# Attention with exact top-64: remainders to GpSimd, inverse roots and values' remainders to VectorE

## The chip, the cores and the metric

One core of a Trainium2 chip runs the kernel as one program. The metric is device time in microseconds, the median over executions; shorter is better. Engines are named as the profile does: PE is TensorE, DVE is VectorE, ACT is ScalarE, POOL is GpSimd, SP issues transfers.

## What is computed

x has 32 batches of 256 rows of 128. The weights of both blocks are shared by all batches.

```python
xn = layernorm(x)
q, k, v = heads(xn @ Wq + bq), heads(xn @ Wk + bk), heads(xn @ Wv + bv)   # 16 heads of 8
qn, kn = q / max(|q|, 1e-12), k / max(|k|, 1e-12)
temp = sigmoid(mean_rows(xn) @ Wt + bt) + 0.5
scores = (qn @ kn.T) / temp                      # 256 x 256 for each batch and head
vals, idx = top_k(scores, 64)                    # the 64 largest of each row, exactly
attn = scatter(softmax(vals)) @ v
attn = attn @ Wo + bo
gate = sigmoid(xn @ Wg + bg)
out = x + gate * attn + (1 - gate) * xn + xn @ sign(Wf).T
```

## The kernel before

**Stages.** The work of one batch is cut into stages, and the stages of different batches overlap in a software pipeline. Iteration i (FIRST = -3 to LAST = 36) does the layernorm of batch i+3 ("ln"), projections and norms of i+2 ("front"), the first counts of i ("c0"), later counts of i-1, i-2 and i-3 ("c1", "c2", "c3"), weights and values of i-4 ("f") and the output of i-5 ("back"). Iterations 5 to 28 are a loop on the chip; those before and after are written out.

**Steps.** An iteration has STEPS = 8 steps g, each for two heads. PE computes the scores of that pair for every stage into three PSUM slots of two banks (L629). A row's 64 largest scores are found by a threshold and a count: for c0, c1 and c2 ACT compares the scores with the threshold as a sign mask (`mask_a`, L857), for c3 DVE does (`mask_d`, L1201); PE adds the masks up to counts (L640). A selection of what lies beside the threshold goes by PE (L660, L663) and DVE's MAX8 (`largest`, L1152). For f, ACT takes the exponential of the scores (L935, into `probs` or `expd` by turns), DVE masks it (L1228), ACT rounds it to f16 as `p_hi` (L902), and DVE forms the remainder `p_lo = weights - p_hi` (L1218), 128x1024. In the next step PE multiplies both halves with the values (`values`, L680). So the remainder that DVE forms in step g is that of the weights of step g-1, and PE waits for it on s_plo in step g.

**The turn.** New thresholds come from the counts by a root search for half of the heads at a time. In steps 7 and 3 (TURN = (7, 3)) PE transposes thresholds (L748) and ACT copies them (L931). POOL does the search itself: a chain of small ops (`turn`, L1347), then `send`, which splits a threshold into three bf16 parts and increments s_thr, and `settle`.

**POOL's order in an iteration** is written out: turn(3) with send and settle; normalise(1) (L1330: sums the parts of the values and multiplies them with `rden`); the inverse roots of the norms of q and k (12 ops, L1494 to L1501: a Newton iteration of three rounds, then s_inv); turn(7) with send and settle; rstd of the layernorm (L1511 to L1516); normalise(0); the remainders of the values (L1519 to L1526). The values v are kept in three parts of lower precision: ACT casts part 0 (L951, s_vp1), POOL forms v - part 0, part 1 from it and part 2 from what remains (s_vparts); SP then stores them and ACT may reuse qkvg.

**DVE's order** is written out too: each step has mask_d, `piece(g, 1)` and `piece(g, 2)`, the remainder p_lo, MAX8 for one head, the masking of the weights, piece(g, 3), MAX8 for the other. `piece(g, pos)` deals out parts of the other stages: `front_piece` (norms, `qkn = qkvg * inv` at L1035), `moment_piece` (moments of the scores, L1064 to L1096), `norm_piece`, `back_piece` (L1124 to L1133).

**Waits.** A chained op waits until all earlier ones of its chain are done, or, with `but`, until all but the last few are:

```python
def wait(self, but=0):
    if self.n > but:
        self.eng.wait_ge(self.sem, self.n - but)

def tt(o, a, b, op, but=0):
    chain.wait(but)
    chain.add(pool.tensor_tensor(o, a, b, op))
```

Behind the last iteration an exact pass mends rows that the search left open; the change doesn't touch it.

Of the kernel before, what the change touches and what calls it, by code (L numbers as in the profile page):

```python
# [20 lines left out]
P = 128  # L21
# [45 lines left out]
STEPS = 8  # L67
NU = B * H // P
# [54 lines left out]
def build(nc, x, Wq, bq, Wk, bk, Wv, bv, Wo, bo, Wt, bt, Wg, bg, Wf, same_head, head_pick, out):  # L123
    ctx = ExitStack()
    with ctx:
# [168 lines left out]
        s_norm2 = csig("s_norm2", front())  # L294
# [16 lines left out]
        s_vparts = csig("s_vparts", front())  # L311
# [176 lines left out]
        def _(sp):  # L488
# [30 lines left out]
            def body(i):  # L519
# [311 lines left out]
        def _(act):  # L831
# [15 lines left out]
            def body(i):  # L847
# [49 lines left out]
                for g in range(STEPS):  # L897
# [12 lines left out]
                    if g == 2 and fr:  # L910
                        wait(act, s_vparts, i, 0)
                        wait_full(act, i, g, "x")
                        act.copy(qkvg[:, :, 0:2 * D], px[:, 0:2 * S].rearrange("p (t c) -> p t c", t=T)).then_inc(s_qkvg.sem, 1)
# [28 lines left out]
                    sign(2, g)  # L942
                    if g == 5 and fr:
# [44 lines left out]
        def _(dve):  # L988
# [17 lines left out]
            def body(i):  # L1006
# [4 lines left out]
                r_back = ring(dve, i, -5, RING_V) if bk else None  # L1011
                px = slot[SLOT["x"]]
# [4 lines left out]
                def front_piece(g, pos):  # L1017
# [4 lines left out]
                    if (g, pos) == (2, 5):  # L1022
# [3 lines left out]
                        dve.tensor_scalar(inv[:, :].bitcast(I32), norm2[:, :].bitcast(I32), -0.5, ROOT_BITS, ALU.mult, ALU.add).then_inc(s_norm2.sem, 1)  # L1026
# [70 lines left out]

                def norm_piece(g, pos):
# [96 lines left out]
                for g in range(STEPS):  # L1195
# [14 lines left out]
                    if on("f", i if g else prev(i)):  # L1210
                        gp = (g - 1) % STEPS
                        wait(dve, s_phi, i, g + on("f", prev(i)))

                        if g > 0 and "v" in jobs(i, g - 1):
                            wait_full(dve, i, g - 1, "v")
                        elif g == 0 and (not static(i) or "v" in jobs(i - 1, 7)):
                            wait(dve, full[SLOT["v"]], i, 0)
                        dve.tensor_tensor(p_lo[gp % 2][:, :, :, :].rearrange("p a t s -> p (a t s)"),  # L1218
                                          weights[gp % 2][:, :, :, :].rearrange("p a t s -> p (a t s)"),
                                          p_hi[gp % 2][:, :, :, :].rearrange("p a t s -> p (a t s)"), ALU.subtract).then_inc(s_plo.sem, 1)  # L1220
# [69 lines left out]
        def _(pool):  # L1290
# [21 lines left out]
            def body(i):  # L1312
# [34 lines left out]
                def turn(g):  # L1347
# [121 lines left out]

                if sets_on(i, TURN[1]):  # L1470
# [97 lines left out]
```

## Time and profile before

| | |
|---|---|
| median of 3 runs | 2023.39 us (2022.52 to 2024.62) |
| profiled execution | 2020.38 us |
| its span | 2018.4 us |
| mean granted clock of PE | 0.900 |
| DVE busy | 1672.7 us, 83% of the span |
| PE busy | 1596.0 us, 79% |
| ACT busy | 1525.3 us, 76% |
| POOL busy | 1524.8 us, 76% |
| fill (to about 220 us), steady loop (to about 1640), drain (to about 1905), exact pass | four stretches |

All times of the trace belong to the profiled execution, counted from its span's start. The busy share is an average over the four stretches. In the steady one a round of the loop takes 52.8 us; only there are all stages at work. A timeline row gives the start, the duration and, in brackets, the idle time of the engine ahead of it and what ended it. An operation's duration includes time in which it was held by another engine.

### The profile page before, as it was taken

Reading aid. Unit: us, or ns where it says so; the run is one execution under the profiler, and the core shown is the slowest. Engines: PE = TensorE matmul, PEld = TensorE weight load, DVE = VectorE, ACT = ScalarE, POOL = GpSimd, SP = SyncE. Lnnn points to the kernel's source line nnn. Section 1 sums busy time; section 2 is a strip of 40 time slices with the busy share of each in tenths; the row PEclk is TensorE's granted clock in tenths of the full one; section 3 lists DMA queues with packets and bytes.
Section 4 is the critical chain, followed back from the end, with each engine's and each line's share of the span. In section 5 each row is a group of like instructions: output and inputs, shape, how many; then the busy total and the mean of one; then the engine's idle time right before and its main releaser. Section 6 shows DMA issues by size and latency. Waiting matters only on the chain. (4 is left out here: it accounts for less than half of the span.)

```text
span 2018.4 us, 69773 instructions
## 1 busy us (share of the span) xinstructions
PE 1596.0 (79%) x21949; PEld 1248.1 (62%) x21950; DVE 1672.7 (83%) x3809; ACT 1525.3 (76%) x2198; POOL 1524.8 (76%) x4113
## 2 busy tenths in 40 slices
PE   2467888989998898988889998899998888776322
PEld 1245666767777677767767777677777777654211
DVE  5222799999999999999999999999999999887555
ACT  2255798888888888888888888888888988653310
POOL 5465788888888888888888888888888888785200
PEclk9855999999999999999999999999999999885555
DMA  1211111111111111111111111111111110000010
GB/s 34 79 58 50 57 50 48 52 49 46 52 53 53 53 53 53 53 51 41 50 53 52 48 49 49 49 50 52 43 53 53 53 53 13 9 8 7 13 57 27
DMA packets 87093, 92.18 MB, mean 46 GB/s; under 512 B 7072, under 2 KB 82400, under 8 KB 82400
## 3 DMA queue, kind: packets, MB, share of 16 engines
q1 hardware_dynamic: 85344, 90.02, 13.0%
q8 instruction: 51, 0.84, 0.2%
q10 hardware_dynamic: 1664, 1.05, 0.2%
q14 instruction: 34, 0.28, 0.0%
HBM read 45.95 MB, written 41.16 MB: 43 GB/s over the span
## 5 line engine op out<-in xcount | busy, mean ns | idle before, releaser
L629 PE MATMUL slot<-q_stack,k_stack 128*128 (+1 forms) x5120 | 818.4, 291 | 192.9 <-DVE mask_d L1201 129.0
L857 ACT ACTIVATE mask_a<-slot 128x1024 bf16<-128x1024 f32 x768 | 763.5, 1024 | 109.8 <-PE slot L629 97.1
L629 PEld LDWEIGHTS slot<-q_stack,k_stack 128*128 (+1 forms) x5120 | 485.5, 100 | 420.1 <-issue 179.8
L1152 DVE MAX8 top<-p_sel 128x8 f32<-128x256 f32 x1024 | 387.0, 418 | 49.7 <-issue 43.0
L1201 DVE TENSOR_SCALAR mask_d<-slot 128x1024 bf16<-128x1024 f32 x256 | 310.7, 1214 | 65.2 <-PE slot L629 62.5
L660 PE MATMUL p_sel<-k_stack,q_stack 128*128 (+1 forms) x1024 | 267.8, 285 | 27.8 <-DVE top L1152 23.2
L663 PE MATMUL p_sel<-neg_ident,mask_d 128*128 128x128 bf16 x2048 | 269.4, 228 | 0.0
L640 PE MATMUL p_cnt<-half_bf,mask_a 128*128 128x1 bf16 x6144 | 232.5, 164 | 14.8 <-ACT mask_a L857 14.1
L640 PEld LDWEIGHTS p_cnt<-half_bf,mask_a 128*128 128x128 bf16 x6144 | 216.9, 97 | 27.4 <-ACT mask_a L857 15.8
L663 PEld LDWEIGHTS p_sel<-neg_ident,mask_d 128*128 128x128 bf16 x2048 | 207.0, 101 | 16.9
L680 PE MATMUL slot<-v_parts,p_hi 128*128 (+1 forms) x2048 | 159.4, 178 | 33.4 <-DVE p_lo L1218 18.5
L935 ACT ACTIVATE expd<-slot,scale_now 128x1024 f32<-128x1024 f32 x128 | 142.5, 1113 | 45.7 <-PE slot L629 34.8
L680 PEld LDWEIGHTS slot<-v_parts,p_hi 128*128 128x128 f16 x2048 | 133.3, 97 | 60.3 <-issue 27.9
L1218 DVE TENSOR_TENSOR p_lo<-probs,p_hi 128x1024 f16<-128x1024 f32 x128 | 162.2, 1268 | 2.4 <-ACT p_hi L902 2.3
L1218 DVE TENSOR_TENSOR p_lo<-expd,p_hi 128x1024 f16<-128x1024 f32 x128 | 160.2, 1252 | 1.9 <-ACT p_hi L902 1.9
L935 ACT ACTIVATE probs<-slot,scale_now 128x1024 f32<-128x1024 f32 x128 | 142.9, 1116 | 19.2 <-PE slot L629 18.9
L1228 DVE SCALAR_TENSOR_TENSOR probs<-slot,probs 128x1024 f32<-128x1024 f32 x128 | 154.5, 1207 | 0.3
L1228 DVE SCALAR_TENSOR_TENSOR expd<-slot,expd 128x1024 f32<-128x1024 f32 x128 | 154.1, 1204 | 0.4 <-ACT expd L935 0.4
L680 PE MATMUL slot<-v_parts,p_lo 128*128 (+1 forms) x2048 | 139.4, 175 | 0.0
L902 ACT CAST p_hi<-expd 128x1024 f16<-128x1024 f32 x128 | 134.6, 1051 | 1.5 <-DVE expd L1228 1.5
L902 ACT CAST p_hi<-probs 128x1024 f16<-128x1024 f32 x128 | 134.8, 1053 | 1.1 <-DVE probs L1228 1.1
L660 PEld LDWEIGHTS p_sel<-k_stack,q_stack 128*128 (+1 forms) x1024 | 101.6, 99 | 41.3 <-DVE top L1152 21.4
(254 smaller groups left out, 3257.3 us busy)
## 6 DMA issues: line engine op xcount, KB each, us to landing
k_stack<-parts_scratch SPq DMA_DIRECT2D x32, 576.0 KB
q_stack<-parts_scratch SPq DMA_DIRECT2D x96, 192.0 KB
parts_scratch<-parts SPq DMA_DIRECT2D x64, 192.0 KB, 2.2
value_scratch<-v_parts SPq DMA_DIRECT2D x32, 200.0 KB, 2.1
q_stack<-thrT SPq DMA_DIRECT2D x320, 12.0 KB
x_in<-in_L_attn_x SPq DMA_DIRECT2D x32, 128.0 KB, 2.2
base_scratch<-base_r SPq DMA_DIRECT2D x32, 128.0 KB, 1.8
gate_scratch<-gate_r SPq DMA_DIRECT2D x32, 128.0 KB, 1.7
```

The lines of the kernel that those rows point to most:

```text
L629: mm = pe.matmul(slot[SLOT[st]][:, hh * 512 + kt * S:hh * 512 + (kt + 1) * S], operand(k_stack, st, h, kt * P, P), operand(q_stack, st, h, ...
L640: mm = pe.matmul(p_cnt[:, c:c + 1], mask[:, hh, kt, qt * P:(qt + 1) * P], col, start=(kt == 0), stop=(kt == T - 1))
L660: pe.matmul(p_sel[:, qt * S:(qt + 1) * S], operand(q_stack, "c3", h, qt * P, P), operand(k_stack, "c3", h, 0, S), start=True, stop=False, ...
L663: mm = pe.matmul(p_sel[:, qt * S + kt * P:qt * S + (kt + 1) * P], m[:, hh, kt, qt * P:(qt + 1) * P], neg_ident[:, :], start=False, stop=Tr ...
L680: mm = pe.matmul(slot[SLOT["v"]][:, (hh * T + qt) * VW:(hh * T + qt + 1) * VW], pr[gp % 2][:, hh, kt, qt * P:(qt + 1) * P], v_parts[:, bas ...
L857: act.activation(mask_a[j][:, :, :, :].rearrange("p a t s -> p (a t s)"), slot[SLOT[C[j]]][:, :], ACT.Sign).then_inc(s_mask[j].sem, 1)
L902: act.copy(p_hi[gp % 2][:, :, :, :].rearrange("p a t s -> p (a t s)"), weights[gp % 2][:, :, :, :].rearrange("p a t s -> p (a t s)")).then ...
L935: act.activation(weights[g % 2][:, :, :, :].rearrange("p a t s -> p (a t s)"), slot[SLOT["f"]][:, :], ACT.Exp, scale=scale_now[:, 0:1]).th ...
L1152: ins = dve.max(top8[gp // 4][:, qt, hp, :], p_sel[:, qt * S:(qt + 1) * S])
L1201: dve.tensor_scalar(mask_d[g % 2][:, :, :, :].rearrange("p a t s -> p (a t s)"), slot[SLOT["c3"]][:, :], 0.0, None, ALU.is_ge).then_inc(s_ ...
L1218: dve.tensor_tensor(p_lo[gp % 2][:, :, :, :].rearrange("p a t s -> p (a t s)"), weights[gp % 2][:, :, :, :].rearrange("p a t s -> p (a t s)"),
L1228: dve.scalar_tensor_tensor(out=weights[g % 2][:, :, :, :].rearrange("p a t s -> p (a t s)"), in0=slot[SLOT["f"]][:, :], scalar=0.0, in1=we ...
```

## The change

1. A helper `remainder(eng, i, g)` holds what stood in DVE's step: the waits and the subtraction. BY_POOL = (0, 3, 7) names the steps in which POOL does it. On POOL remainder(0) stands at the very start of the iteration ahead of turn(3), remainder(3) between normalise(1) and turn(7), remainder(7) at the end behind normalise(0). DVE keeps steps 1, 2, 4, 5 and 6.
2. The inverse roots go from 12 POOL ops to 9 chained DVE ops (two of a round's factors in one instruction), three each at (step 3, pos 0), (3, 3) and (3, 4). The semaphore s_norm2 goes.
3. The values' remainders leave POOL. DVE forms v - part 0 at (0, 0) of the next iteration, ACT casts part 1 in step 0 behind its sign masks, DVE forms part 2 at (1, 2). SP's store and ACT's reuse of qkvg wait for that.
4. In the turn the last ops of the search are interleaved, so that fewer of them wait for the one just before.

```diff
+BY_POOL = (0, 3, 7)
...
+        def remainder(eng, i, g):
+
+            if not on("f", i if g else prev(i)):
+                return
+            gp = (g - 1) % STEPS
+            wait(eng, s_phi, i, g + on("f", prev(i)))
+            if g > 0 and "v" in jobs(i, g - 1):
+                wait_full(eng, i, g - 1, "v")
+            elif g == 0 and (not static(i) or "v" in jobs(i - 1, 7)):
+                wait(eng, full[SLOT["v"]], i, 0)
+            eng.tensor_tensor(p_lo[gp % 2][:, :, :, :].rearrange("p a t s -> p (a t s)"),
+                              weights[gp % 2][:, :, :, :].rearrange("p a t s -> p (a t s)"),
+                              p_hi[gp % 2][:, :, :, :].rearrange("p a t s -> p (a t s)"), ALU.subtract).then_inc(s_plo.sem, 1)
...
-                    wait(sp, s_vparts, i, 0)
+                    wait(sp, s_vparts, i, 1)
...
+                    if g == 0 and on("front", prev(i)):
+                        wait(act, s_vrest, i, 1)
+                        act.copy(v_parts[:, bass.ds(ring(act, i, 1, RING_V), 1), :, :, DH:2 * DH].rearrange("p r t h d -> p (r t) h d"),
+                                 v_rest[:, :, :].rearrange("p t (h d) -> p t h d", h=H)).then_inc(s_vp2.sem, 1)
...
+                    if g == 3 and pos in (0, 3, 4):
+                        chain.wait()
+                        chain.add(dve.tensor_tensor(inv_t[:, :], inv[:, :], inv[:, :], ALU.mult))
+                        chain.wait()
+                        chain.add(dve.scalar_tensor_tensor(out=inv_t[:, :], in0=inv_t[:, :], scalar=-0.5, in1=norm2[:, :], op0=ALU.mult, op1=ALU.mult))
+                        chain.wait()
+                        ins = dve.scalar_tensor_tensor(out=inv[:, :], in0=inv_t[:, :], scalar=1.5, in1=inv[:, :], op0=ALU.add, op1=ALU.mult)
...
+                    if (g, pos) == (0, 0):
+                        wait(dve, s_vp1, i, 0)
+                        dve.tensor_tensor(vr, qkvg[:, :, 2 * D:3 * D].rearrange("p t (h d) -> p t h d", h=H), vp(0), ALU.subtract).then_inc(s_vrest.sem, 1)
+                    if (g, pos) == (1, 2):
+                        wait(dve, s_vp2, i, 1)
+                        dve.tensor_tensor(vp(2), vr, vp(1), ALU.subtract).then_inc(s_vparts.sem, 1)
...
+                    if g not in BY_POOL:
+                        remainder(dve, i, g)
...
-                        ts(u_b[:], u_b[:], -1.0, ALU.mult, 2.0, ALU.add)
-                        tt(u_w[:], u_w[:], u_b[:], ALU.mult)
-                    if moving:
-                        tt(u_w[:], u_w[:], elo, ALU.mult)
                         tt(u_ti[:], hi, lo, ALU.subtract, but=1)
+                        ts(u_b[:], u_b[:], -1.0, ALU.mult, 2.0, ALU.add, but=1)
                         tt(u_tn[:], u_e[:], flat(step_r[f][:]), ALU.mult, but=1)
+                        tt(u_w[:], u_w[:], u_b[:], ALU.mult, but=1)
+                        tt(u_in[:], u_e[:], u_e[:], ALU.mult, but=1)
+                        tt(u_w[:], u_w[:], elo, ALU.mult, but=1)
...
+                if 0 in BY_POOL:
+                    remainder(pool, i, 0)
                 if sets_on(i, TURN[1]):
                     wait(pool, s_thrT, i, 0)
                 turn(TURN[1])
...
-                    for k in range(3):
-                        tt(inv_t[:, :], inv[:, :], inv[:, :], ALU.mult)
-                        tt(inv_t[:, :], inv_t[:, :], norm2[:, :], ALU.mult)
-                        ts(inv_t[:, :], inv_t[:, :], -0.5, ALU.mult, 1.5, ALU.add)
-                        if k < 2:
-                            tt(inv[:, :], inv[:, :], inv_t[:, :], ALU.mult)
...
+                for g in (3, 4):
+                    if g in BY_POOL:
+                        remainder(pool, i, g)
...
-                if on("front", i):
-                    r = ring(pool, i, 2, RING_V)
...
-                    wait(pool, s_vp1, i, 1)
-                    tt(vr, qkvg[:, :, 2 * D:3 * D].rearrange("p t (h d) -> p t h d", h=H), vp(0), ALU.subtract)
-                    tt(vp(1), vr, ones_col[:, 0:1].rearrange("p (a b c) -> p a b c", a=1, b=1).broadcast_to([P, T, H, DH]), ALU.mult)
...
+                if 7 in BY_POOL:
+                    remainder(pool, i, 7)
```

What moves is seen in the order of the instructions. POOL, before, in the loop from the end of normalise(1) (`attn`) on:

```order
L1343 TENSOR_TENSOR attn<-av_t,rden 128x2x64 [waits s_pchain]
L1318 TENSOR_TENSOR inv_t<-inv 128x64 [waits s_pchain,s_norm2]
L1318 TENSOR_TENSOR inv_t<-inv_t,norm 128x64 [waits s_pchain]
L1322 TENSOR_SCALAR inv_t<-inv_t 128x64 [waits s_pchain]
L1318 TENSOR_TENSOR inv<-inv,inv_t 128x64 [waits s_pchain]
L1318 TENSOR_TENSOR inv_t<-inv 128x64 [waits s_pchain]
L1318 TENSOR_TENSOR inv_t<-inv_t,norm 128x64 [waits s_pchain]
L1322 TENSOR_SCALAR inv_t<-inv_t 128x64 [waits s_pchain]
L1318 TENSOR_TENSOR inv<-inv,inv_t 128x64 [waits s_pchain]
```

and in the changed kernel at the same place:

```order
L1379 TENSOR_TENSOR attn<-av_t,rden 128x2x64 [waits s_pchain]
L371 REGISTER_ALU
L371 REGISTER_ALU [waits s_phi]
L435 TENSOR_TENSOR p_lo<-expd,p_hi 128x1024 [waits s_full2]
L371 REGISTER_ALU
L1354 TENSOR_TENSOR u_d<-thr,ends 128x2x48 [waits s_pchain,s_cnt,s_thrT]
L1358 TENSOR_SCALAR r_left<-cnt 128x16 [waits s_pchain]
L1358 TENSOR_SCALAR u_e<-cnt 128x48 [waits s_pchain]
```

The roots are gone, and one op of 128x1024 stands between normalise(1) and the next turn, behind a wait for ACT (s_phi) and for the slot of the values.

DVE, before, from the mask of step 0 to the first MAX8 behind it:

```order
L1201 TENSOR_SCALAR mask_d<-slot 128x1024 [waits s_full1]
L369 ISA
L1070 TENSOR_REDUCE mom<-sq 128x32 [waits s_mom]
L1071 TENSOR_TENSOR mean<-mean 128x32
L369 ISA
L369 ISA [waits s_phi]
L1218 TENSOR_TENSOR p_lo<-probs,p_hi 128x1024 [waits s_full2]
L369 REGISTER_ALU
L369 REGISTER_ALU [waits s_thr]
L1149 MEMSET sel_mark 128x1 [waits s_sel]
L1152 MAX top_0<-p_sel 128x8 x2
```

and in the changed kernel:

```order
L1246 TENSOR_SCALAR mask_d<-slot 128x1024 [waits s_full1]
L371 REGISTER_ALU
L1137 ISA [waits s_vp1]
L1137 TENSOR_TENSOR sq<-qkvg,v_parts 128x2x128
L371 ISA
L1102 TENSOR_REDUCE mom<-sq 128x32 [waits s_mom]
L1103 TENSOR_TENSOR mean<-mean 128x32
L371 REGISTER_ALU
L371 REGISTER_ALU [waits s_thr]
L1194 MEMSET sel_mark 128x1 [waits s_sel]
L1197 MAX top_0<-p_sel 128x8 x2
```

The subtraction of the values (named `sq`, whose memory it uses, from `qkvg` and `v_parts`) has come in ahead of the moments, and p_lo has gone from ahead of MAX8.

DVE, before, from the remainder in step 3 to the mask of step 4:

```order
L369 REGISTER_ALU [waits s_phi]
L1218 TENSOR_TENSOR p_lo<-expd,p_hi 128x1024 [waits s_full2]
L369 REGISTER_ALU
L1149 MEMSET sel_mark 128x1 [waits s_sel]
L1152 MAX top_0<-p_sel 128x8 x2
L1228 SCALAR_TENSOR_TENSOR probs<-slot,probs 128x1024 [waits s_exp]
L1149 MEMSET sel_mark 128x1 [waits s_sel]
L1152 MAX top_0<-p_sel 128x8 x2
L1201 TENSOR_SCALAR mask_d<-slot 128x1024 [waits s_full1,s_sel]
```

and in the changed kernel, from the MAX8 in the same step:

```order
L1197 MAX top_0<-p_sel 128x8 x2
L1264 SCALAR_TENSOR_TENSOR probs<-slot,probs 128x1024 [waits s_exp]
L1050 TENSOR_TENSOR inv_t<-inv 128x64 [waits s_dchain]
L1052 SCALAR_TENSOR_TENSOR inv_t<-inv_t,norm 128x64 [waits s_dchain]
L1054 SCALAR_TENSOR_TENSOR inv<-inv_t,inv 128x64 [waits s_dchain]
L1050 TENSOR_TENSOR inv_t<-inv 128x64 [waits s_dchain]
L1052 SCALAR_TENSOR_TENSOR inv_t<-inv_t,norm 128x64 [waits s_dchain]
L1054 SCALAR_TENSOR_TENSOR inv<-inv_t,inv 128x64 [waits s_dchain]
L371 REGISTER_ALU
L1194 MEMSET sel_mark 128x1 [waits s_sel]
L1197 MAX top_0<-p_sel 128x8 x2
L1246 TENSOR_SCALAR mask_d<-slot 128x1024 [waits s_full1,s_sel]
```

Two rounds of the roots (six ops, each waiting for the one before it) stand between the masking of the weights and the second MAX8, ahead of the mask of step 4. The first round stands behind the mask of step 3.

## Rows read from the trace of the kernel before

**Rows 1.** Windows, 740 to 1268 us: busy us of PE, PEld, DVE, ACT, POOL, then PEclk
```profile
740.00:1268.00 528.00, 477.37 (x6791) 373.48 (x6790) 490.35 (x1104) 466.93 (x667) 450.42 (x1211) 0.97 0.15 50
```

**Rows 2.** Waits of the same stretch: us in total, times, longest us
```profile
POOL sq L1318 <- ACT v_parts L951: 32.9, 10, 4.1
PE slot L629 <- DVE mask_d L1201: 30.2, 66, 1.1
...
DVE mask_d L1201 <- PE slot L629: 15.6, 30, 1.0
...
POOL step_r L1318 <- POOL step_r L1318: 3.2, 19, 0.2
```

**Rows 3.** Timeline of DVE, step 3: start us, us, then the operation
```profile
953.25 1.22 DVE L1228 SCALAR_TENSOR_TENSOR probs<-slot,probs 128x1024 f32<-128x1024 f32 x1
...
956.13 1.23 DVE L1201 TENSOR_SCALAR mask_d<-slot 128x1024 bf16<-128x1024 f32 x1 [0.97 <-PE slot L629]
```

**Rows 4.** Timeline of ACT and PE, step 3
```profile
952.10 1.12 ACT L935 ACTIVATE probs<-slot,scale_now 128x1024 f32<-128x1024 f32 x1
...
954.27 0.34 PE L680 MATMUL slot<-v_parts,p_hi 128*128 x2
```

**Rows 5.** Timeline of DVE, step 0 and the start of step 1
```profile
930.23 1.23 DVE L1201 TENSOR_SCALAR mask_d<-slot 128x1024 bf16<-128x1024 f32 x1 [0.44 <-PE slot L629]
...
931.87 0.18 DVE L1071 TENSOR_TENSOR mean<-mean 128x32 f32<-128x32 f32 x1
...
933.25 0.43 DVE L1152 MAX8 top<-p_sel 128x8 f32<-128x256 f32 x1
...
935.96 0.41 DVE L1152 MAX8 top<-p_sel 128x8 f32<-128x256 f32 x1
936.50 1.22 DVE L1201 TENSOR_SCALAR mask_d<-slot 128x1024 bf16<-128x1024 f32 x1
```

**Rows 6.** DVE's costliest groups, 740 to 1268 us: count, busy us, mean ns
```profile
L1218 DVE TENSOR_TENSOR p_lo<-probs,p_hi 128x1024 f16<-128x1024 f32 x40 | 50.5, 1262 | 0.0
```

**Rows 7.** Timeline of POOL, the end of its round and its middle
```profile
926.87 0.45 POOL L1318 TENSOR_TENSOR av_t<-av_s,av 128x128 f32<-128x128 f32 x1
...
929.23 0.69 POOL L1318 TENSOR_TENSOR sq<-qkvg,v_parts 128x256 f32<-128x256 f32 x1 [1.43 <-ACT v_parts L951]
...
932.08 1.31 POOL L1322 TENSOR_SCALAR u_e<-cnt 128x48 f32<-128x48 f32 x1
...
951.39 1.27 POOL L1318 TENSOR_TENSOR inv_t<-inv 128x64 f32<-128x64 f32 x1
...
956.48 0.32 POOL L1501 TENSOR_TENSOR inv<-inv,inv_t 128x64 f32<-128x64 f32 x1
```

**Rows 8.** Timeline of DVE and POOL: a held op, and the same free
```profile
46.47 0.19 DVE L1086 SCALAR_TENSOR_TENSOR mom<-mom,var 128x32 f32<-128x32 f32 x1
46.70 0.19 DVE L1088 SCALAR_TENSOR_TENSOR devz<-mom,dev 128x32 f32<-128x32 f32 x1
...
938.22 0.59 POOL L1318 TENSOR_TENSOR ends<-ends,u_d 128x192 f32<-128x192 f32 x1
...
938.37 0.49 DVE L1088 SCALAR_TENSOR_TENSOR devz<-mom,dev 128x32 f32<-128x32 f32 x1
```

**Rows 9.** Timeline of ACT at the end of step 7
```profile
928.52 0.47 ACT L951 CAST v_parts<-qkvg 128x256 f32 x1
...
930.23 1.05 ACT L902 CAST p_hi<-probs 128x1024 f16<-128x1024 f32 x1
```

**Rows 10.** Timeline of DVE, step 7
```profile
924.90 0.42 DVE L1129 SCALAR_TENSOR_TENSOR res<-gate_r,res 128x256 f32<-128x256 f32 x1
```

**Rows 11.** Timeline of DVE in the fill, iteration -2
```profile
33.30 1.02 DVE L1035 TENSOR_TENSOR qkn<-qkvg,inv 128x256 f32<-128x256 f32 x2 [4.08 <-POOL inv L1501]
```

**Rows 12.** Timeline of POOL and PE in the drain, step 3 of iteration 30
```profile
1687.40 0.41 POOL L1343 TENSOR_TENSOR attn<-av_t,rden 128x128 f32<-128x128 f32 x1
...
1688.23 0.20 PE L680 MATMUL slot<-v_parts,p_hi 128*128 128x25 bf16 x2
```

More of the change, by code:

```diff
@@ L310, in build @@
         s_vp1 = csig("s_vp1", front())
-        s_vparts = csig("s_vparts", front())
+        s_vrest = csig("s_vrest", lambda i: on("front", prev(i)))
+        s_vp2 = csig("s_vp2", lambda i: on("front", prev(i)))
+        s_vparts = csig("s_vparts", lambda i: on("front", prev(i)))
         s_parts = csig("s_parts", front())
@@ L910, in body @@
                     if g == 2 and fr:
-                        wait(act, s_vparts, i, 0)
+                        wait(act, s_vparts, i, on("front", prev(i)))
                         wait_full(act, i, g, "x")
@@ L1011, in body @@
                 r_back = ring(dve, i, -5, RING_V) if bk else None
+                r_last = ring(dve, i, 1, RING_V) if on("front", prev(i)) else None
                 px = slot[SLOT["x"]]
@@ L1025, in front_piece @@
                         chain.wait()
-                        dve.tensor_scalar(inv[:, :].bitcast(I32), norm2[:, :].bitcast(I32), -0.5, ROOT_BITS, ALU.mult, ALU.add).then_inc(s_norm2.sem, 1)
+                        chain.add(dve.tensor_scalar(inv[:, :].bitcast(I32), norm2[:, :].bitcast(I32), -0.5, ROOT_BITS, ALU.mult, ALU.add))
+                    if g == 3 and pos in (0, 3, 4):
[5 more added lines that the diff above has]
+                        ins = dve.scalar_tensor_tensor(out=inv[:, :], in0=inv_t[:, :], scalar=1.5, in1=inv[:, :], op0=ALU.add, op1=ALU.mult)
+                        if pos < 4:
+                            chain.add(ins)
+                        else:
+                            ins.then_inc(s_inv.sem, 1)
                     if (g, pos) == (3, 1):
@@ L1096, in moment_piece, with value_piece @@
                         dve.tensor_scalar(step_next[:, bass.ds(r_t0, 1)].rearrange("p r t h -> p (r t) h"), dev[:], KAPPA, None, ALU.mult).then_inc(s_t0.sem, 1)
+                def value_piece(g, pos):
+                    r = r_last
+                    vp = lambda k: v_parts[:, bass.ds(r, 1), :, :, k * DH:(k + 1) * DH].rearrange("p r t h d -> p (r t) h d")
+                    vr = v_rest[:, :, :].rearrange("p t (h d) -> p t h d", h=H)
+                    if (g, pos) == (0, 0):
[4 more added lines that the diff above has]
+                        dve.tensor_tensor(vp(2), vr, vp(1), ALU.subtract).then_inc(s_vparts.sem, 1)
                 def norm_piece(g, pos):
@@ L1138, in piece @@
                         moment_piece(g, pos)
+                        value_piece(g, pos)
                     if fr:
@@ L1209, in body @@
                     piece(g, 2)
[L1210 to L1220, printed above, removed]
+                    if g not in BY_POOL:
+                        remainder(dve, i, g)
                     if on("c3", i):
```

22 lines of the change are left out of this document (6 added, 16 removed).

## The prediction

> **What bounds the kernel now.** I read first how busy each engine is in a steady stretch of 528 us [rows 1]: DVE for 490.35 us, 93% of it, POOL for 450.42, 85%. DVE is the fullest, but not full. So I asked next for the waits of the same stretch [rows 2]. It holds ten rounds of the loop, since the wait for ACT's cast of the values comes ten times: 52.8 us a round. The reader is to see three things. POOL's one long wait is that one, 32.9 us, 3.3 us a round: it has some room. DVE waits 15.6 us for the PE slots that mask_d reads, in 30 of 80 steps. PE in turn waits 30.2 us for mask_d. DVE and PE thus release one another in a ring, and the question for each operation taken off DVE or laid on it is whether its step is one where DVE waits.
>
> For that I read DVE's timeline in the steps touched. In step 3 it stands idle for 0.97 us, for PE, before the mask_d of step 4 [rows 3]. The masking of the weights in that step starts at 953.25, just after ACT's exponential ended (952.10 + 1.12 = 953.22), and PE does the values at 954.27 [rows 3, 4]. After step 7 the idle time is 0.44 us, before the mask_d at 930.23; the next mask_d stands at 936.50, 0.13 us after the MAX8 ahead of it ended (935.96 + 0.41) [rows 5].
>
> **The change, part by part.** The program makes 27 steady rounds, iterations 3 to 29.
>
> (a) Three remainders leave DVE, 1.25 us each (mean 1.262 in one of the two forms) [rows 6]. In step 3 and step 7 what follows is the masking, and ACT's exponential sets when that starts; in step 0 the MAX8 that follows waits for PE's selection about as long. I take 0 for all three; the other bound is the whole 3.75 us a round.
>
> (b) They go to POOL. The trace has no op of 128x1024 there. From 128x128 (0.45) to 128x256 (0.69) a POOL subtraction or sum grows by 0.24 us [rows 7]; six times that for 768 more makes 2.13 us. In proportion to 0.69 it would be 2.8. I take 2.2, near the first, since the small ops show a fixed part, and keep 2.0 to 2.8. The Trainium skill, GPSIMD Engine Reference, section 3.1, times an fp32 add of 2048 elements at 4497 ns; an estimate of half of that is 2.25 us, and the sum would stay where it is.
>
> (c) Locks. DVE's L1088 took 0.49 us at 938.37, while POOL's update of ends ran from 938.22 for 0.59; both ended together. At 46.70 it took 0.19 [rows 8]. The other way round, POOL's u_e at 932.08 took 1.31 us while DVE's p_lo ran [rows 7]. So DVE ops with two SBUF inputs and POOL ops exclude each other, and 2.2 us is longer than any such lock now. The Trainium skill, SBUF — State Buffer, "Who interferes with whom", has whichever issues first get the shared ports for the whole instruction. These rows agree. By it alone each two-input op of DVE within a moved remainder would wait for its end, and the gain of moving be given back there.
>
> Step 0: the new subtraction of the values takes the place at 931.37, right behind mask_d. DVE gets there before POOL: p_hi ends at 931.28 (930.23 + 1.05), and POOL took 0.24 us to follow ACT at 929.23 (928.52 + 0.47 = 928.99) [rows 7, 9]. POOL then holds the ports from 931.7 to 933.9. L1071, two inputs, now at 931.87 [rows 5], waits until then, and the MAX8 comes at 933.9 instead of 933.25: +0.64, less 0.2 of slack before the next mask_d: **+0.44** (0 to 0.7).
>
> (d) Inverse roots: 12 POOL ops, 951.39 to 956.80 [first and last in rows 7], become 9 chained DVE ops at 0.23 us start to start (46.47 to 46.70) [rows 8]: 2.07 us. Three take the place of p_lo in step 3 and are free. Six stand behind the masking: 1.38 us against 0.97 of slack: **+0.4**. On POOL, the turn whose u_e is at 932.08 starts 2.35 later, loses that op's stall (0.65) and 0.5 by (f), so normalise(1) ends at 952.6 instead of 951.4, and remainder(3) at 954.8. PE wants it at 954.27 [rows 4]. That is the same step and the same slack, so the two don't add; they make its range 0.35 to 0.8.
>
> (e) The values' remainders: one DVE op at step 0 (under (c)), one in step 1, where DVE has no slack: 0.42 us (as L1129 [rows 10]), less 0.07 of overlap: **+0.35**. ACT's copy, 0.47 or less [rows 9], stands behind the sign masks of step 0, where ACT is not what DVE waits for: 0. POOL's wait of 3.3 us and its three ops (2.4) go.
>
> (f) The turn's new order drops three full waits of 0.17 (3.2 us over 19 [rows 2]): 0.5 us a turn, on POOL alone. POOL's round becomes 52.8 - 3.3 - 5.4 - 2.4 + 6.6 - 1.0 = 47.3 us: off the path.
>
> (g) Step 7: remainder(7) follows normalise(0), which starts some 2.5 us earlier than its av_t shows at 926.87 [rows 7] (its turn starts at 954.8 instead of 956.8, and has (f)), so it could start near 925.2. L1129, two inputs, stands at 924.90 [rows 10]. If DVE is first it costs nothing, if POOL is, 1.3 less the slack of 0.44: 0.85. **+0.1** (0 to 0.85).
>
> Steady round: 0.44 + 0.4 + 0.35 + 0.1 = 1.3 us (0.7 to 2.4); x 27 = **+35**.
>
> Fill: DVE waits 4.08 us for iteration -2's roots, until 33.30 [rows 11]. Nine ops at 0.23 in place of this wait save 2.0, and 0.5 goes with the hand-overs: **-2.5**, once; later iterations of the fill wait for DMAs.
>
> Drain: from iteration 30 the steps are short, and POOL is nearly the bound: its normalise(1) ends at 1687.81 and PE takes the step's values at 1688.23 [rows 12]. A remainder in between ends 1.8 us late, and later where the turn was pushed by the one of step 0; of four such iterations some is absorbed: **+5** (0 to 15).
>
> Total 35 - 2.5 + 5 = +37.5 on the profiled execution's 2020.4. The median of the runs is 3.0 us above that execution: 2020.4 + 37.5 + 3.0 = **2061 us**.
>
> **Rivals.** (A) Faster. DVE's total sets the round: it is 93% busy [rows 1], and its idle time before mask_d belongs to the ring and closes when DVE's work shrinks. For it: PE waits for mask_d 66 times [rows 2]. Against: the exponentials of steps 3 and 7 don't move, and the work is added outside those steps. DVE then has 3.75 less and 2.07 + 0.75 more, -0.93 a round, -25; with -2.5 and +5 about 2001 us. (B) Gains and losses offset in the steady rounds to within 0.15 us: about 2024. (C) Slower still: POOL wins the races of steps 0 and 7 in half of the rounds. In step 0 the values' subtraction then waits for the remainder (+0.85 more), in step 7 L1129 does (+0.75 more): 0.8 a round, 2083 us. It decides once POOL starts before 931.4 or 924.9. (D) The remainders do on POOL what is said, but it is longer, 2.8 us: +0.6 in step 0 and in step 3, 32 more in all, 2093.
>
> A round in which locks eat what the moves save is (C) here. The Trainium skill, Perfetto Trace Analysis, "Optimizing Scalar/DVE Operations", says that moving work between these two engines "might not help"; that rule speaks for 2023 or above.
>
> **How the numbers follow.** A measurement of this kernel tells about 0.2% (4 us) from none. My forecast (2045 to 2075) has 0.44, (C) 0.09, (D) 0.05, (A) 0.31, (B) 0.11, of which 0.10 within 0.2% and 0.01 slower. Faster 0.31, same 0.10, slower 0.59. Both signs have weight, so the range runs from (A)'s centre, 2001, to 2084, just past (C): outside lie nearly half of (A) and (D), some 0.18.
>
> **What would show it.** Right: a round of about 54.1 us; p_lo on POOL near 2.2 us; L1071 lasting near 2 us in step 0; in step 3 no idle time of DVE's own before mask_d, or PE's values waiting for POOL's p_lo; a drain where PE waits for POOL. Wrong: a round under 52.8 us with DVE's busy time down by some 25 us, which is (A), or L1129 near 2 us, which is (C).

## The result, and the profile after

The changed kernel takes 2143.26 us (median of 4 runs, 2134.5 to 2147.72), the kernel before beside it 2022.95: a ratio of 1.0599, with an interval of 1.0576 to 1.0621. It is slower, as forecast, but by 120 us where I had 38, far outside the range that ended at 2084.

The page of the changed kernel: the span, and the busy time of each engine with its number of instructions.

```profile
span 2146.0 us, 69685 instructions
PE 1641.7 (77%) x21949; PEld 1279.5 (60%) x21950; DVE 1768.0 (82%) x4065; ACT 1540.3 (72%) x2230; POOL 1482.7 (69%) x3729
...
q8 instruction: 87, 1.43, 0.3%
```

The last line counts packets of program code (packets, MB, share). The kernel before has fewer:

```profile
q8 instruction: 51, 0.84, 0.2%
```

DVE's busy time has gone up by 95 us, though 96 operations of 1.25 us left it. POOL's has gone down. The window of the same stretch as in [rows 1], and its waits (us in total, times, longest):

```profile
740.00:1268.00 528.00, 451.93 (x6248) 352.05 (x6244) 485.61 (x1090) 433.70 (x623) 403.05 (x1009) 0.93 0.14 46
```

```profile
POOL p_lo L435 <- ACT p_hi L918: 52.4, 12, 5.0
...
PE slot L645 <- DVE mask_d L1246: 25.4, 54, 1.2
...
DVE mask_d L1246 <- PE slot L645: 17.2, 22, 4.8
...
PE slot L645 <- DVE temp_w L1063: 14.0, 9, 2.0
```

DVE is 92% busy, against 93% before, but a round now takes 57.9 us. POOL waits more than before, in front of p_lo for ACT, so it is not late: in this stretch PE has no wait for POOL's p_lo at all. But for one of 0.3 us at 290 us, it has such waits only at the end of the program, here 1750 to 2146 us:

```profile
PE slot L696 <- POOL p_lo L435: 20.2, 8, 7.9
```

Together with its waits for DVE's p_lo these are 27 us, against 18.5 at the end of the kernel before.

PE's clock (the column after POOL) fell from 0.97 to 0.93. And there is a wait that [rows 2] do not have: PE for temp_w L1063, nearly once a round, up to 2.0 us.

Where the time went comes from the starts of mask_d, 256 in both timelines, paired by their number. Up to iteration 3 the changed kernel is 0.8 us ahead, at iteration 30 it is 114.9 behind, at the last mask_d 124.3, at the end of the span 127.6. So of the loss 115.7 us lie in the 27 steady rounds, 4.3 us in each, and 12.7 in drain and exact pass. By steps (means over 23 rounds, iterations 5 to 27, of the distance from one mask_d to the next; a step's name is that of the mask that begins it):

| profile | steps 0+1 | step 3 | step 7 | round |
|---|---|---|---|---|
| before | 13.54 | 6.60 | 7.12 | 53.21 |
| changed | 14.37 | 8.95 | 8.46 | 57.87 |

Step 3 is the largest loss. Its timeline in the changed kernel, all engines, start and duration:

```profile
949.53 2.13 POOL L435 TENSOR_TENSOR p_lo<-expd,p_hi 128x1024 f16<-128x1024 f32 x1
949.68 2.05 DVE L1054 SCALAR_TENSOR_TENSOR inv<-inv_t,inv 128x64 f32<-128x64 f32 x1
...
951.66 0.41 DVE L1061 TENSOR_TENSOR base_r<-slot,x_in 128x256 f32 x1
951.99 0.20 DVE L1063 TENSOR_SCALAR temp_w<-slot,bias_t 128x1 f32<-128x1 f32 x1
...
952.45 1.77 PE L645 MATMUL slot<-q_stack,k_stack 128*128 x8 [1.65 <-DVE temp_w L1063]
...
953.40 1.02 ACT L873 ACTIVATE mask_a<-slot 128x1024 bf16<-128x1024 f32 x1 [1.82 <-PE slot L645]
...
956.89 1.22 DVE L1246 TENSOR_SCALAR mask_d<-slot 128x1024 bf16<-128x1024 f32 x1 [0.58 <-PE slot L645]
```

This is the mechanism in step 3. POOL's remainder starts at 949.53. The third operation of the roots, two inputs in SBUF, 0.23 us when free, wants to start 0.15 us later and ends with it, after 2.05. Behind it on DVE stand base_r and temp_w, which read the PSUM slot that PE needs for its next scores. PE waits 1.65 us for temp_w, ACT 1.82 for PE. And PE's clock falls. The windows of that step, with the granted clock as the number behind POOL's:

```profile
949.20:950.80 1.60, 1.54 (x20) 1.15 (x20) 1.53 (x3) 0.71 (x3) 1.60 (x2) 1.00 0.00 0
950.80:952.40 1.60, 0.01 (x1) 0.00 (x0) 1.60 (x5) 0.79 (x1) 0.85 (x1) 1.00 0.03 7
952.40:954.00 1.60, 1.55 (x8) 1.14 (x9) 1.60 (x4) 0.59 (x1) 0.00 (x0) 0.58 0.03 9
954.00:955.60 1.60, 1.60 (x34) 1.46 (x32) 1.31 (x8) 1.29 (x2) 0.00 (x0) 0.50 0.06 15
```

Before the idle time the clock is at 1.00 (2.4 GHz), behind it at 0.50 (1.2 GHz): these eight score matmuls take 1.77 us, those at the same place of step 7, below, 1.04.

The other rounds show how the loss hangs on where POOL's remainder falls. In all 23 of them one operation of the roots is held. In 6 rounds POOL starts 0.3 to 0.6 us after mask_d: the held operation lasts 1.4 to 1.7 us, PE waits 1.1 to 1.4 for temp_w, its clock stays at 1.00, and step 3 takes 7.8 to 8.2 us. In the other 17 POOL starts 0.9 to 1.9 us after it: the held operation lasts 2.0 to 2.1 us, PE waits 1.6 to 2.0, the mean clock of the step is 0.70 to 0.83, and it takes 9.0 to 9.8 us.

Step 7 of the same round, and then its end:

```profile
978.27 2.13 POOL L435 TENSOR_TENSOR p_lo<-expd,p_hi 128x1024 f16<-128x1024 f32 x1
978.30 2.38 DVE L1173 SCALAR_TENSOR_TENSOR res<-gate_r,res 128x256 f32<-128x256 f32 x1
...
979.26 1.04 PE L645 MATMUL slot<-q_stack,k_stack 128*128 x8
...
987.72 1.98 PE L645 MATMUL slot<-q_stack,k_stack 128*128 x8 [4.68 <-issue]
...
988.79 1.23 DVE L1246 TENSOR_SCALAR mask_d<-slot 128x1024 bf16<-128x1024 f32 x1 [4.77 <-PE slot L645]
```

POOL is first by 0.03 us, and L1173, 0.42 us in [rows 10] as L1129, takes 2.38; it is held in all 23 rounds. The wait of 4.68 us behind it is another thing: PE waits for nothing that the profile shows. It comes in 4 of the 23 rounds, always between step 7 and step 0, makes that step 7 about 5 us longer than the others, 20 us in all, and 9 packets of program code (q8) move in the 50 us from there on. The page has 87 such packets, that of the kernel before 51: 36 more, 4 x 9.

Step 0 is as predicted in kind. POOL's remainder starts first, L1103 (L1071 in [rows 5]) is held to its end, and the MAX8 follows:

```profile
928.62 2.13 POOL L435 TENSOR_TENSOR p_lo<-probs,p_hi 128x1024 f16<-128x1024 f32 x1 [5.01 <-ACT p_hi L918]
...
929.17 1.62 DVE L1103 TENSOR_TENSOR mean<-mean 128x32 f32<-128x32 f32 x1
...
930.88 0.43 DVE L1197 MAX8 top<-p_sel 128x8 f32<-128x256 f32 x1
```

### The profile page after: what moved, and what is told of

The parts are those of the page before. It is cut to its first block and busy times, and to the rows that moved or that the text cites. A ratio compares the mean times of both kernels' runs of the same rounds, so it can differ in the third digit from the quotient of the medians.

```text
span 2146.0 us, 69685 instructions
## 1 busy us (share of the span) xinstructions
PE 1641.7 (77%) x21949; PEld 1279.5 (60%) x21950; DVE 1768.0 (82%) x4065; ACT 1540.3 (72%) x2230; POOL 1482.7 (69%) x3729
## 5 line engine op out<-in xcount | busy, mean ns | idle before, releaser
L645 PE MATMUL slot<-q_stack,k_stack 128*128 (+1 forms) x5120 | 852.3, 301 | 241.1 <-DVE mask_d L1246 121.3
L873 ACT ACTIVATE mask_a<-slot 128x1024 bf16<-128x1024 f32 x768 | 767.5, 1024 | 184.4 <-PE slot L645 168.3
L645 PEld LDWEIGHTS slot<-q_stack,k_stack 128*128 (+1 forms) x5120 | 498.8, 103 | 482.0 <-issue 236.6
L676 PE MATMUL p_sel<-k_stack,q_stack 128*128 (+1 forms) x1024 | 278.1, 293 | 58.0 <-DVE top L1197 54.3
L679 PE MATMUL p_sel<-neg_ident,mask_d 128*128 128x128 bf16 x2048 | 280.7, 234 | 0.0
L679 PEld LDWEIGHTS p_sel<-neg_ident,mask_d 128*128 128x128 bf16 x2048 | 213.0, 104 | 20.2
L435 POOL TENSOR_TENSOR p_lo<-probs,p_hi 128x1024 f16<-128x1024 f32 x32 | 69.3, 2165 | 149.8 <-ACT p_hi L918 149.8
L1354 POOL TENSOR_TENSOR u_d<-thr,ends 128x96 f32<-128x96 f32 x68 | 27.2, 400 | 204.3 <-issue 109.4
L435 POOL TENSOR_TENSOR p_lo<-expd,p_hi 128x1024 f16<-128x1024 f32 x64 | 136.2, 2128 | 33.5 <-ACT p_hi L918 17.5
```

The lines of the kernel that those rows point to most:

```text
L435: eng.tensor_tensor(p_lo[gp % 2][:, :, :, :].rearrange("p a t s -> p (a t s)"), weights[gp % 2][:, :, :, :].rearrange("p a t s -> p (a t s)"),
L645: mm = pe.matmul(slot[SLOT[st]][:, hh * 512 + kt * S:hh * 512 + (kt + 1) * S], operand(k_stack, st, h, kt * P, P), operand(q_stack, st, h, ...
L676: pe.matmul(p_sel[:, qt * S:(qt + 1) * S], operand(q_stack, "c3", h, qt * P, P), operand(k_stack, "c3", h, 0, S), start=True, stop=False, ...
L679: mm = pe.matmul(p_sel[:, qt * S + kt * P:qt * S + (kt + 1) * P], m[:, hh, kt, qt * P:(qt + 1) * P], neg_ident[:, :], start=False, stop=Tr ...
L873: act.activation(mask_a[j][:, :, :, :].rearrange("p a t s -> p (a t s)"), slot[SLOT[C[j]]][:, :], ACT.Sign).then_inc(s_mask[j].sem, 1)
```

## The experiments

Three theories are tested. Theory L: the loss is the lock, a DVE operation held for the length of POOL's remainder, with what stands behind it in DVE's order. Theory W (rival A of the prediction turned round): DVE's sum of work sets the round, and the added operations are the loss. Theory P: PE waits for remainders that POOL brings late. All ratios are to the kernel before on the same chip, with 95% intervals; the steps are worked out as above.

**1. How much was there to gain?** The kernel before, with DVE's remainder in steps 0, 3 and 7 over 128 of 1024 elements; the rest of it is left out.

```diff
-                        dve.tensor_tensor(p_lo[gp % 2][:, :, :, :].rearrange("p a t s -> p (a t s)"),
+                        n = 128 if g in (0, 3, 7) else 1024
+                        dve.tensor_tensor(p_lo[gp % 2][:, :, :, :].rearrange("p a t s -> p (a t s)")[:, 0:n],
...
```

> The kernel before, with DVE's remainder of the weights in steps 0, 3 and 7 formed over 128 of the 1024 elements (the rest of it is left out). This takes some 1.0 us off DVE in each of the three steps and adds nothing anywhere, so it is the most that moving them to POOL could bring. Theory L, with my step (a): the exponential of ACT and the selection of PE set what follows, so 0 to 0.3 us a round: 2012 to 2021 us. Theory W (DVE's sum of work sets the round): 27 x 3.1 = 84 us faster, 1937 us.

2020.58 us, ratio 1.0004 (0.9991 to 1.0016). Taking 3 us of work a round off DVE, in the steps the change chose, gives nothing. W is out, and my step (a) held for this kernel. What this run doesn't say is that added operations are free: that is experiment 4.

**2. All remainders on DVE.**

```diff
-BY_POOL = (0, 3, 7)
+BY_POOL = ()
```

> The changed kernel with BY_POOL = (): all remainders of the weights back on DVE; roots, values' remainders and the turn's order as changed. Theory L (lock: a DVE operation with two SBUF inputs that frees something for PE is held for the 2.1 us of POOL's remainder): the held L1054 and L1173 are free again. What stays is DVE's added work, nine root operations and two of the values. In step 3 that is 0.7 us ahead of the remainder and 1.38 behind the masking, less the old slack of 0.97: +1.1; in steps 0 and 1 +0.6 to +0.9. So about +2 us a round, 2070 to 2085 us. Theory W (DVE is the bound by its sum of work, so moving the remainders away did help and the added operations are the loss): slower than the changed kernel by 27 x 3.75 = 100 us, 2240 us.

2056.48 us, 1.0182 (1.0153 to 1.0211): 87 us faster than the changed kernel with more work on DVE. The direction is L's; the size is better than expected. Step 3 lasts 7.49, steps 0+1 14.00.

**3. Short remainders on POOL.** The changed kernel, `n = 128` in place of 1024 in POOL's three; the rest is left out.

> The changed kernel with POOL's three remainders over 128 of the 1024 elements (the rest is left out): about 0.45 us instead of 2.13, at the same places in every queue. Theory L: L1054, L1103 and L1173 fall below 0.8 us, step 3 to at most 7.1, and the whole to 2035 to 2055 us. If the 2.13 us operations were not the cause, it stays near 2143.

2037.44 us, 1.0102 (1.0081 to 1.0123). POOL's remainder in its groups from 740 to 1268 us (count, busy us, mean ns):

```profile
L436 POOL TENSOR_TENSOR p_lo<-expd,p_hi 128x128 f16<-128x128 f32 x20 | 11.1, 554 | 0.0
...
L436 POOL TENSOR_TENSOR p_lo<-probs,p_hi 128x128 f16<-128x128 f32 x10 | 6.2, 618 | 58.7 <-ACT p_hi L919 58.7
```

Step 3 is 6.98 us against 8.95, steps 0+1 13.60 against 14.37, step 7 7.11. Nothing was moved in any queue, only the length of three POOL operations cut, and 106 us went. So the length of POOL's operations is the cause. By itself this would fit P too, as short remainders also come earlier; but PE waits for none of POOL's remainders in the steady rounds of the changed kernel (above), and experiment 8 changes nothing on POOL. P is out for the steady rounds; at the end of the program PE waits some 9 us more for remainders than before, of the 12.7 lost there.

This version is also 19 us faster than that of experiment 2, with 1.0102 against 1.0182, and its step 3 is 6.98 against 7.49. Once the roots stand on DVE, a remainder fewer in step 3 is worth something; in the kernel before it was worth nothing.

**4. The roots alone on DVE**, all else as before:

```diff
+                    if g == 3 and pos in (0, 3, 4):
+                        chain.add(dve.tensor_tensor(inv_t[:, :], inv[:, :], inv[:, :], ALU.mult))
...
-                    wait(pool, s_norm2, i, 1)
-                    for k in range(3):
```

> The kernel before with the inverse roots alone moved to DVE. From the version with all remainders on DVE, whose step 3 is 0.9 us longer: 27 x 0.9 less 2.5 in the fill: 2043 us, with step 3 at 7.5 us and the six chained operations behind the masking seen ahead of the MAX8. If the roots are free in the 0.97 us of slack, 2021.

2052.93 us, 1.0163 (1.0133 to 1.0192), 10 us above what I expected. Step 3 is 7.56 us, 0.96 longer than before. Its timeline of DVE shows the chain of six behind the masking and no idle time before the mask:

```profile
969.83 1.20 DVE L1238 SCALAR_TENSOR_TENSOR probs<-slot,probs 128x1024 f32<-128x1024 f32 x1
970.95 0.21 DVE L1028 TENSOR_TENSOR inv_t<-inv 128x64 f32<-128x64 f32 x1
...
972.24 0.29 DVE L1032 SCALAR_TENSOR_TENSOR inv<-inv_t,inv 128x64 f32<-128x64 f32 x1
972.46 0.42 DVE L1162 MAX8 top<-p_sel 128x8 f32<-128x256 f32 x1
...
973.14 1.20 DVE L1211 TENSOR_SCALAR mask_d<-slot 128x1024 bf16<-128x1024 f32 x1
```

So the roots are nearly all of what the version with all remainders on DVE lost.

**5. The values' remainders alone** off POOL, all else as before (the same lines as point 3 of the change).

> The kernel before with the values' remainders alone moved off POOL. By my term (e) 0.35 us a round, with what the subtraction at step 0 adds: steps 0 and 1 together 0.4 us longer, 13.9 to 14.0 us instead of 13.6, and 27 x 0.4 = 11 us: 2031 us. If the roots account for all that the version with all remainders on DVE lost, it is 2021.

2022.71 us, 1.0007 (0.9993 to 1.0021): nothing that can be told, against the 11 us forecast. Steps 0+1 are 13.66, against 13.54.

**6. The turn's order alone.**

> The kernel before with the new order of the turn's last operations alone. POOL has 3.3 us of room a round, so its operations end earlier and nothing else moves: within 0.2% of 2023 us by every theory, perhaps 2 to 5 us less through the drain, where POOL is nearly the bound. Code fetches of PE in the steady loop, if they come with the turn's order, would show as 5 us rounds.

2017.98 us, 0.9988 (0.9973 to 1.0003): no difference that can be told, as all expected. No version tried beats the kernel before clearly; this one is the nearest.

**7. Which remainder costs?** BY_POOL was set to each single step and each pair, the roots and all else as changed.

> The changed kernel with BY_POOL = (3,): only the remainder in step 3 on POOL. Theory L: the largest lock stays where it was, so step 3 keeps its +2.3 us; steps 0 and 7 lose theirs. If POOL's remainder still meets the roots ahead of base_r: 2023 + 27 x 3.1 = 2107 us, with a DVE operation of the roots near 2 us. Theory W: 27 x 2.5 = 67 us slower than the changed kernel, 2210 us. Theory P (PE waits for remainders that POOL brings late): PE's values in step 3 wait for POOL's p_lo as before, and steps 0 and 7 get cheaper.

> The changed kernel with BY_POOL = (7,). Against the version with all remainders on DVE (2056 us): theory L: L1173 is held near 2.4 us each time by POOL's remainder, and step 7 gets 0.4 us longer, 7.5: 2067 us. Theory P: PE would wait for POOL's p_lo in step 7. Theory W: 27 x 1.25 = 34 us faster, 2022 us.

> The changed kernel with BY_POOL = (0,). The single remainders of steps 3 and 7 cost next to nothing against none on POOL (2059.6 and 2057.2 against 2056.5 us), while all three cost 87 us more. Theory L, as now sharpened: a hold costs by where it falls, and the remainder of step 0 delays POOL's whole round by 2.1 us. Alone it holds L1103 in step 0 by about 1.6 us, so 27 x 0.4 = 11 us more: 2067 us. If remainder 0 is the bad one by itself, it is above 2100.

> The changed kernel with BY_POOL = (0, 3). Theory L: the remainder of step 0 pushes that of step 3 about 1 us into step 3, where it meets the third root operation (L1054) instead of the first, so that base_r, temp_w and with them PE's next scores come 1 us later than with BY_POOL = (3,): step 3 at 8.9 us instead of 7.9, 2059.6 + 27 x (1.0 + 0.4) = 2097 us. If the three simply add up: 2070 us.

> The changed kernel with BY_POOL = (0, 7). Theory L: step 3 is as without a remainder on POOL (7.5 us), step 0 has the held L1103 and step 7 the held L1173, later by 2 us than with (7,) alone and so for its full 2.1 us: 2056 + 27 x (0.4 + 0.4) = 2078 us. PE's code fetches of 5 us, if they hang on POOL's order in step 7 to step 0, show here too.

> The changed kernel with BY_POOL = (3, 7). Theory L with the remainder of step 0 as the one that shifts POOL's round: without it the remainder of step 3 starts 0.5 us after the mask begins, as with (3,) alone, and step 3 stays at 7.9 us; step 7 gets at most 0.4 us longer. 2060 to 2071 us. If it is the mere number of remainders on POOL that costs: near 2110 us, as with (0, 3).

| BY_POOL | us | ratio (interval) | steps 0+1 | step 3 | step 7 |
|---|---|---|---|---|---|
| () | 2056.48 | 1.0182 (1.0153 to 1.0211) | 14.00 | 7.49 | 7.10 |
| (3,) | 2059.59 | 1.0193 (1.0163 to 1.0222) | 13.69 | 7.88 | 7.12 |
| (7,) | 2057.15 | 1.0186 (1.0162 to 1.0211) | 13.90 | 7.49 | 7.19 |
| (0,) | 2081.98 | 1.0296 (1.0271 to 1.0320) | 14.51 | 7.62 | 7.11 |
| (3, 7) | 2061.74 | 1.0192 (1.0175 to 1.0209) | 13.64 | 7.89 | 7.75 |
| (0, 7) | 2088.55 | 1.0336 (1.0313 to 1.0360) | 14.48 | 7.63 | 7.12 |
| (0, 3) | 2117.45 | 1.0487 (1.0453 to 1.0521) | 14.52 | 8.80 | 7.14 |
| (0, 3, 7) | 2143.26 | 1.0599 (1.0576 to 1.0621) | 14.37 | 8.95 | 8.46 |

The costs don't add: 3 and 7 are all but free, alone and together, 0 costs 25 us alone, and 3 costs 35 us more once 0 is there. The last 26 us come with 7: in the changed kernel's rounds without a code fetch step 7 is 7.6 us against 7.14 with (0, 3), 12 us in all, and the fetches add up to 20 in the profile shown, 5 in that of experiment 9. (0,), (0, 7) and (0, 3) came out 15, 10 and 20 us above what I had expected; with (0, 3) step 3 was near its 8.9, but steps 0+1 grew by 0.8 us over (3,) and not by 0.4. (7,) came out 10 us below: L1173 lasts at most 1.50 us there, not 2.4. For (3,) I had expected 2107; it missed because there, without the remainder of step 0, POOL's starts 0.5 us after the mask begins, and not 1.6 as in the round shown of the changed kernel. The timeline of (3,):

```profile
969.14 2.13 POOL L435 TENSOR_TENSOR p_lo<-expd,p_hi 128x1024 f16<-128x1024 f32 x1 [2.07 <-ACT p_hi L918]
...
969.68 1.67 DVE L1050 TENSOR_TENSOR inv_t<-inv 128x64 f32<-128x64 f32 x1
...
972.72 0.54 PE L645 MATMUL slot<-q_stack,k_stack 128*128 x3 [1.25 <-DVE temp_w L1063]
```

and its windows from then on:

```profile
971.40:972.70 1.30, 0.07 (x2) 0.00 (x0) 1.23 (x6) 0.86 (x1) 0.00 (x0) 1.00 0.00 0
972.70:974.20 1.50, 1.48 (x25) 1.22 (x26) 1.50 (x4) 0.77 (x1) 0.00 (x0) 1.00 0.06 16
```

The first 0.5 of POOL's 2.13 us now lie under mask_d, which reads PSUM and is not lengthened (1.21 us at most in 23 rounds); the held operation lasts 1.67 us instead of 2.05. PE waits 1.25 us instead of 1.65, and its clock stays at 1.00. Over the step 3 of 21 rounds the mean granted clock was 0.84 in the changed kernel, 0.87 with (0, 3), 1.00 with (3,). The pair (3, 7), run to tell this from a cost by number, was as L said: 2061.74, and step 3 at 7.89.

For (0, 7) I expected L1173 to be held as in the changed kernel; it was, in 1 of 23 rounds. The timeline of (0, 7):

```profile
1006.86 0.43 DVE L1173 SCALAR_TENSOR_TENSOR res<-gate_r,res 128x256 f32<-128x256 f32 x1
1006.87 2.42 POOL L435 TENSOR_TENSOR p_lo<-expd,p_hi 128x1024 f16<-128x1024 f32 x1
```

Here DVE is first by 0.01 us, and POOL's operation is the one that is lengthened, from 2.13 to 2.42.

**8. What stands behind the held operation.** The first round of the roots moved behind base_r and temp_w:

```diff
-                    if g == 3 and pos in (0, 3, 4):
+                    if g == 3 and pos in (2, 3, 4):
```

> The changed kernel with the first round of the roots at (3, 2), behind base_r and temp_w, instead of at (3, 0) ahead of them. Same work, same locks. Theory L, in its sharper form (the held operation costs because base_r and temp_w, which free PSUM slot 2 for PE's scores, stand behind it): PE's wait for temp_w L1063 of 14 us in ten rounds goes and step 3 falls from 8.9 to about 7 us: 2143 - 27 x 1.8 = 2094 us. Theory W: same work in the same step, no change, 2143. Theory P: no change.

2100.07 us, 1.0386 (1.0355 to 1.0418), 43 us less for the same work and the same lock (here an operation of the roots is held for 2.0 to 2.15 us too, in 18 of 23 rounds). Theory P had no change. Step 3 is 8.00 us, 1 us less and not 1.9: PE's wait for temp_w is gone, but the MAX8 behind the roots is late, and PE waits 1.0 us for that:

```profile
987.04 2.15 DVE L1050 TENSOR_TENSOR inv_t<-inv 128x64 f32<-128x64 f32 x1
...
990.53 0.28 PE L676 MATMUL p_sel<-k_stack,q_stack 128*128 x1 [1.01 <-DVE top L1197]
```

The mean clock of step 3 is 0.99 here, against 0.84 in the changed kernel, so the gain is that of the earlier release and of the clock together.

**9. The changed kernel again.**

> The changed kernel once more, for a second profile. Four rounds of its profile had a stall of PE of 4.7 us at the turn from step 7 to step 0 with fetches of program code beside it, 21 us in all. If that belongs to the kernel it shows again, 3 to 6 times, and the time is 2134 to 2148 us; if it was chance, the profile has none and is near 2122 us.

2136.29 us, 1.0569 (1.0541 to 1.0597). Step 3 is 8.98 again. Of the code fetches there was one, and neither branch of the expectation came out, neither 3 to 6 of them nor a time near 2122:

```profile
q8 instruction: 60, 0.98, 0.2%
```

60 packets, 51 + 9, and one step 7 of 12.7 us. The (3, 7) profile has 60 and one such step as well; all other profiles have 51 and none. So such a stall, with its fetch, costs 5 us and belongs to some rounds of some runs. What sets it off stays open.

## Why the prediction was wrong

The direction was right, and the mechanism named in (c), the lock, is the one that decides; but it was not looked for in step 3, where it costs most. The steady round was to grow by 1.3 us and grew by 4.7 (4.3 over all 27).

**Step (d) is the one that failed.** It had +0.4 for the roots (0.35 to 0.8), and it says of the roots and POOL's remainder of step 3: "That is the same step and the same slack, so the two don't add". What I measured for step 3 is +2.35 us, half of the round's loss. Two things were wrong in it. I placed POOL's remainder on the old timeline, at 952.6 to 954.8, and looked only at who waits for its result. Counted from the mask of step 0 the place was right (22.4 us; the profile has 22.3), but in that round the losses of steps 0 and 1 had moved DVE's step 3 by 1.4 us the other way (0.9 in the mean of 23 rounds), so that POOL's operation fell on the roots at the step's start. And I applied the lock of (c) to the operations that stood in the trace, not to those that the change itself adds. With POOL's remainders short, step 3 is 6.98, +0.38: the +0.4 was right for the roots without the lock. The rest is the lock, base_r and temp_w behind it, and PE's clock at half speed.

**Step (c)**, +0.44 (0 to 0.7) for step 0: from all on DVE to (0,) steps 0+1 grow by 0.51, and DVE's subtraction was first in most rounds, as assumed. That part was right. But the whole kernel lost 25.5 us by it, 0.9 a round: steps 2 and 3 grow too, by 0.23 and 0.13 us, and why they do is not shown. A second effect, the 2.1 us by which it delays POOL's whole round, was in the sum only for the drain; it moved the start of remainder(3) from 0.5 to mostly 1.5 to 1.9 us behind mask_d, and so the lock to its full length.

**Step (g)**, +0.1 for a race that could cost 0.85: POOL won it in all 23 rounds, not in a few. The cost is about 0.4 us in step 7. In the two timelines shown the engines are 0.01 and 0.03 us apart, which no reading of the trace before could tell.

**Step (e)**, +0.35: alone it is not to be told from 0 (1.0007). I took step 1 as one without slack from a single round. Over 23 rounds before, step 1 takes 6.7 to 6.9 us where step 0 takes 6.3 to 6.8, and 6.2 to 6.4 where step 0 takes 7.1 to 7.9, so one round was not enough to read its slack from. With the roots on DVE as well, steps 0+1 are 0.24 us longer than with the roots alone (14.00 against 13.76). Where the rest of the 0.35 went is not shown.

**Steps (a), (b) and (f)** held: the gain is 0 in the kernel before, POOL's operation takes 2.13 us (2.2 taken), the turn's order changes nothing. That POOL stays off the path in the steady rounds held too. The fill gave 0.8 instead of 2.5 us, drain and exact pass cost 12.7 instead of 5.

**Not in the sum:** PE's clock, which fell in step 3 and which no term has, and the stalls with code fetches, 20 us in the profile shown and 5 in the second.

Of the rivals (C) was nearest, a lost race with DVE held for the full time, but priced at 0.8 us a round for steps 0 and 7 and not at step 3. (A), to which I gave 0.31, is refuted by experiment 1 for the kernel before: idle time in front of mask_d does not close when DVE's work shrinks elsewhere. The 93% of [rows 1] told less than the 0.97 us in [rows 3], and I should have given the second more weight. The Trainium skill says of this lock, SBUF — State Buffer, "Who interferes with whom", that issue order decides who blocks. The two timelines of L1173 agree: where POOL is first by 0.03 us DVE takes 2.38 us for 0.42 us of work, and where DVE is first by 0.01 us it takes 0.43 and POOL 2.42 instead of 2.13.

## What to carry to other kernels

Before work is moved to GpSimd, first shorten it where it stands and time that: here nothing came back in the kernel before, so there was nothing to move for. When a long GpSimd operation is added, list every VectorE operation with two inputs in SBUF that can meet it, those which the change adds among them, and look at what stands behind each in VectorE's order: a release of PSUM that TensorE waits for made of a held 0.2 us operation 2 us of the round. Keep such operations behind the releases (43 us here). To place the long one where VectorE reads PSUM should help as well: mask_d was never lengthened by it, and step 3 was 7.9 us with a quarter of the long operation under mask_d. No run placed it there whole.

## What was not expected of the hardware

In the round shown an idle time of PE of 1.65 us in step 3 was followed by stretches with a granted clock of 0.58 and 0.50, with (3,) one of 1.25 us by none. The length of the idle time alone does not decide it. In the first profile of the changed kernel one round has a wait of 1.70 us, a mean clock of 0.81 in step 3 and 9.03 us for the step; in the second profile a round with the same wait, behind a root operation held for the same 2.00 us, keeps its clock and takes 8.42 (the two waits, and a window behind each, first and second profile in turn):

```profile
432.88 1.31 PE L645 MATMUL slot<-q_stack,k_stack 128*128 x8 [1.70 <-DVE temp_w L1063]
...
602.17 1.20 PE L645 MATMUL slot<-q_stack,k_stack 128*128 x8 [1.70 <-DVE temp_w L1063]
```

```profile
434.40:436.00 1.60, 1.60 (x40) 1.48 (x38) 1.43 (x9) 1.31 (x3) 0.00 (x0) 0.50 0.06 15
...
603.70:605.30 1.60, 1.60 (x42) 1.43 (x38) 1.43 (x9) 1.28 (x3) 0.00 (x0) 1.00 0.06 15
```

So the clock alone is 0.6 us of step 3 in that pair. The other 1.4 us, from the 6.98 with short remainders to 8.42, come with the held operation and the wait behind it. What decides whether the clock falls stays open. The kernel before has such rounds in step 0: it takes 6.3 to 6.8 us there with a mean clock of 1.00, or 7.1 to 7.9 with one of 0.56 to 0.77.

The race of two engines was decided within 0.01 to 0.03 us where it is shown. Its outcome repeats round after round in some kernels and not in others: L1173 lasts over 1.4 us in 23 of 23 rounds of the changed kernel and in 1 of 23 with (0, 7), but in 14 of 23 in experiment 8. PE stood still for 4.7 to 5.3 us in 4 rounds, with 9 packets of program code each, in kernels whose number of PE instructions is that of the kernel before (21949).
